# GpSimd clears a small tile, and waits for that write, between the scatters of token rows

## The chip, the cores and the metric

The kernel runs on one core of one Trainium2 chip. The metric is the device time of one execution in microseconds. Five engines work beside each other and are tied by semaphores: TensorE (PE in the rows, PEld for its weight loads), VectorE (DVE), ScalarE (ACT), GpSimd (POOL) and SyncE (SP). Transfers run on 16 DMA engines; a transfer raises its semaphore by 16 when it has landed.

## The reference

A block of a model over 2 x 1024 tokens of 256 numbers each, in float32: an attention with 16 heads and a bias, a second attention with 8 heads, a mixture of experts, and a selection of tokens for a last dense block. What matters here is the mixture of experts, cut to its core (hidden size 256, 8 experts of 128, the best 2 of them per token, a shared expert of 256):

```python
scores = jax.nn.softmax(logits, axis=-1)
topk_w, topk_idx = jax.lax.top_k(scores, 2)
topk_w = topk_w / (topk_w.sum(-1, keepdims=True) + 1e-20)
gp = _leaky(jnp.einsum('th,ehm->etm', x, w_gate))
up = jnp.einsum('th,ehm->etm', x, w_up)
y_all = jnp.einsum('etm,emh->eth', gp * up, w_down)
y_sel = y_all[topk_idx, jnp.arange(T)[:, None], :]
y = (y_sel * topk_w[..., None]).sum(1).reshape(b, s, h)
p = _leaky(hidden_states @ sw_gate) * (hidden_states @ sw_up) @ sw_down
y = y + p
```

## The kernel before

The program is a row of stages, each a block in which every engine has its own instruction list, written out by hand; the order on an engine is the order in the code, and nothing reorders it. The attentions take the first 194 us. The mixture of experts and the last dense block are one stage, in the function `program`, and the change lies in it.

The stage goes like this. The tokens stand in SBUF as 16 tiles `AI` of 128 rows, each row 256 numbers and one more column that holds an index. TensorE computes the router's logits, VectorE (lines 2612 to 2670) the two best experts of each token and, for each of its two picks, a slot: slots are rows of the DRAM tensor `XS`, sorted by expert, in 39 blocks of 128. The slots stand in `SI`.

Then two things run beside each other.

- **The scatters.** GpSimd sends each tile of tokens to its slots in `XS`, one indirect DMA of 128 rows of 1028 bytes a tile: 16 for the first pick (line 2358), 16 for the second (line 2366, in two groups of 8). Ahead of each group of 8 it waits for the first pick's scatters of the same tiles (semaphores `s_g0`), rewrites the index column with an iota (line 2362) and waits for that. SyncE waits until all 32 have landed (`s_g0`, `s_g1`) and then loads the blocks of `XS` into a ring of six buffers `XB` (line 2316).
- **The shared expert.** Eight jobs: TensorE computes gate and up into `psG` and `psU` (`gate_up`, line 2394, 8 matmuls of 512 columns in all, counted twice in the rows as float32 takes two passes), VectorE takes the two through `SA`, `LK` and `HH` (lines 2687, 2688, 2691), and TensorE multiplies `HH` with the down weights into `psY` (`down`, line 2405). TensorE's list is `gate_up(n + 1)`, then six reads of expert numbers from SBUF into registers (line 2443, only from job 1 on, 39 in all), then `down(n)`. VectorE's wait ahead of `SA` is on `gu_done`, which the last matmul of `gate_up` raises; TensorE's wait ahead of `down` is on `hh_done`. After every second job VectorE copies `psY` to `Y` (line 2696).

When the jobs are through and `XB` is in, the 39 blocks follow in a pipeline: TensorE turns the tokens (line 2460), multiplies them with the weights of the block's expert (lines 2470, 2480, 2488), VectorE and ScalarE work between, and GpSimd scatters each block's result to `YS` (line 2374). After that, `YS` is read back, the two picks are weighted and added, and the last dense block ends the program.

Of the kernel before, what the change touches and what calls it, by code (L numbers as in the profile page):

```python
# [12 lines left out]
P = 128  # L13
B, N, D = 2, 1024, 256
TB = N // P
NT = B * TB
# [69 lines left out]
def program(nc, x, bias1, cond, mask, g_in, null_bias, wq1, wkv1, wo1, g_out, wq2T, bq2, wk2T, bk2, wv2T,  # L86
            bv2, gamma, wtT, wgT, w_gate, w_up, w_down, sw_gate, sw_up, sw_down, w_router, w_block, out):
    top = ExitStack()
    with top:
        taken = []  # L90

        def once(name):

            taken.append(name)
            return f"{name}_{taken.count(name)}"

        def tensor(stack, name, shape, dt=F32):
            return stack.enter_context(nc.sbuf_tensor(once(name), shape, dt))
# [6 lines left out]
        def sem(stack, name):  # L105
            sems[0] += 1
            return stack.enter_context(nc.semaphore(name))
# [2043 lines left out]
        with ExitStack() as s3:  # L2151
# [6 lines left out]
            with ExitStack() as st:  # L2158
# [29 lines left out]
                CMP = tensor(st, "CMP", [P, E, NT])  # L2188
                BEF = tensor(st, "BEF", [P, E, E])
                nbk = tensor(st, "nbk", [P, E])  # L2190
                bof = tensor(st, "bof", [P, E])
                SLB = tensor(st, "SLB", [P, NT, E])
                SL = tensor(st, "SL", [P, 2, NT, E])
# [41 lines left out]
                s_ex = sem(st, "s_ex")  # L2235
                s_g0 = [sem(st, f"s_g0{g}") for g in range(2)]
                s_i1 = sem(st, "s_i1")
                s_g1 = sem(st, "s_g1")
                gu_done = sem(st, "gu_done")
                hh_done = sem(st, "hh_done")  # L2240
# [89 lines left out]
                @blk.gpsimd  # L2330
                def _(pool):

                    pool.memset(tri[:, :, :], 1.0).then_inc(s_con, 1)
                    pool.memset(upper[:, :], 1.0).then_inc(s_con, 1)
                    pool.memset(ones[:, :], 1.0).then_inc(s_con, 1)
                    pool.memset(low[:, :], 1.0).then_inc(s_con, 1)
                    pool.memset(one_b[:, :], 1.0).then_inc(s_con, 1)
                    pool.iota(exp_i[:, :], [[1, NT]], base=0, channel_multiplier=0).then_inc(s_con, 1)
                    pool.iota(blk_i[:, :], [[1, NBK]], base=0, channel_multiplier=0).then_inc(s_con, 1)
                    pool.wait_ge(s_con, 7)  # L2340
                    pool.affine_select(out=tri[:, :, :], in_=tri[:, :, :], compare_op=ALU.is_gt, fill=0.0, base=0,
                                       pattern=[[1, E], [-1, E]], channel_multiplier=0).then_inc(s_con, 1)
                    pool.affine_select(out=upper[:, :], in_=upper[:, :], compare_op=ALU.is_gt, fill=0.0, base=0,
                                       pattern=[[1, P]], channel_multiplier=-1).then_inc(s_con, 1)
                    pool.affine_select(out=low[:, :], in_=low[:, :], compare_op=ALU.is_gt, fill=0.0, base=0,
                                       pattern=[[-1, P]], channel_multiplier=1).then_inc(s_con, 1)

                    pool.wait_ge(s_same, 2)
                    pool.affine_select(out=earlier[:, :, :], in_=earlier[:, :, :], compare_op=ALU.is_gt, fill=0.0, base=0,
                                       pattern=[[E, NT], [1, E]], channel_multiplier=-1).then_inc(s_earlier, 1)  # L2350

                    home = AI[:, :, D:D + 1].bitcast(I32)
                    pool.iota(home, [[2 * P, NT], [1, 1]], base=0, channel_multiplier=2).then_inc(s_i1, 1)
                    pool.wait_ge(s_i1, 1)
                    pool.wait_ge(s_pre, 16)
                    pool.wait_ge(s_route, SLOT_IDS)
                    for t in range(NT):
                        pool.indirect_dma_start(XS[:, :], bass.IndirectOffsetOnAxis(ap=SI[:, 0, t:t + 1], axis=0),  # L2358
                                                AI[:, t, :], None).then_inc(s_g0[t // TB], 16)
                    for g in range(2):  # L2360
                        pool.wait_ge(s_g0[g], 16 * TB)
                        pool.iota(home[:, TB * g:TB * g + TB, :], [[2 * P, TB], [1, 1]], base=2 * N * g + 1,
                                  channel_multiplier=2).then_inc(s_i1, 1)
                        pool.wait_ge(s_i1, g + 2)
                        for t in range(TB * g, TB * g + TB):
                            pool.indirect_dma_start(XS[:, :], bass.IndirectOffsetOnAxis(ap=SI[:, 1, t:t + 1], axis=0),  # L2366
                                                    AI[:, t, :], None).then_inc(s_g1, 16)

                    for b in range(NBK):
                        i = b % RING  # L2370
                        pool.wait_ge(s_ib, b + 1)
                        pool.wait_ge(yb_done, b + 1)
                        for n in range(SUB):
                            pool.indirect_dma_start(  # L2374
                                YS[:, :], bass.IndirectOffsetOnAxis(ap=IB[:, b, n:n + 1], axis=0),
                                YB[i][:, n, :], None, bounds_check=2 * NTOK - 1, oob_is_err=False).then_inc(s_ys[i], 16)
# [427 lines left out]
```

## Time and profile before

| what | value |
|---|---|
| device time, median of 3 runs | 422.46 us (413.87 to 424.45) |
| the profiled execution: device time | 415.07 us |
| its span in the trace | 413.4 us |
| busy: TensorE, VectorE, ScalarE, GpSimd | 75%, 50%, 33%, 36% of the span |

The profiled execution is one of its own; its time stands 1.67 us over its span and 7.4 us under the median of the three runs. A row of an engine is an instruction or a run of equal ones: when it started (from the span's start), how long it took, engine, line, operation, the tiles written and read, and in brackets how long the engine had been idle before it and what ended that.

### The profile page before, as it was taken

The numbers are of one execution on the slowest core, as the hardware profiler recorded it, in microseconds if no ns is written. First come the engines' busy times: TensorE is split into PE (matmuls) and PEld (weight loads), VectorE is DVE, ScalarE is ACT, GpSimd is POOL, SyncE is SP. The second block draws the span as 40 slices with busy tenths as digits, with TensorE's granted clock in tenths as the row PEclk, the third lists the DMA queues.
The fourth block names the chain that finished last, engine by engine and source line by source line (L and its number), as shares of the span: only waits on it lengthen the run. The fifth ranks groups of instructions, "written<-read, shape, count | busy, mean of one in ns | idle before, by whom it ended". The sixth has DMA issues, their size and how long they took to land.

```text
span 413.4 us, 5732 instructions
## 1 busy us (share of the span) xinstructions
PE 308.1 (75%) x1625; PEld 210.2 (51%) x1625; DVE 205.8 (50%) x748; ACT 135.7 (33%) x428; POOL 150.3 (36%) x243
## 2 busy tenths in 40 slices
PE   0499999979999778683857960598999994188920
PEld 0246677557856444342524530356888882145810
DVE  0735445334623365772573320555555552577596
ACT  0146777552011466530200000003555552034400
POOL 1309998860020001258017776001566565000000
PEclk9999999999998758977986987699999998569985
DMA  4879920000089000000002222203455430650005
GB/s 123 213 198 288 302 66 2 2 1 2 0 249 247 2 1 2 0 0 10 18 0 102 104 102 102 76 0 89 151 163 165 138 106 28 221 186 0 2 29 175
DMA packets 36185, 37.84 MB, mean 92 GB/s; under 512 B 5423, under 2 KB 31792, under 8 KB 36147
## 3 DMA queue, kind: packets, MB, share of 16 engines
q1 hardware_dynamic: 31762, 28.90, 24.3%
q0 software_dynamic: 3408, 8.41, 5.8%
q8 instruction: 17, 0.28, 0.3%
q10 hardware_dynamic: 976, 0.08, 0.2%
q14 instruction: 22, 0.17, 0.1%
HBM read 21.74 MB, written 16.55 MB: 93 GB/s over the span
## 4 chain that ended last, share of the span: by engine, by line
PE 27%; DVE 11%; another core or an unknown queue 7%; issue 4%; DMA 2%; ACT 1%; POOL 1%; POOLq 0%; DVEq 0%; SPq 0%
PE psU L2470 8%; PE psY L2488 3%; PE psY L2521 2%; PE psG L2460 2%; PE psY L2405 2%; PE psU L2536 2%; PE psU L2394 2%; PE psG L2394 2%; DVE WGU L2759 2%; DVE GT L2738 1%; DVE WGU L2763 1%; DMA YR<-YS 1%; PE psG L2515 1%; DVE HH L2691 1%
## 5 line engine op out<-in xcount | busy, mean ns | idle before, releaser
L2374 POOL DMA_INDIRECT YS<-YB,IB x39 | 38.4, 985 | 54.0 <-DVE IB L2701 30.4
L2470 PE MATMUL psU<-WGU,XT 128*128 x156 | 40.3, 381 | 0.3 <-ACT XT L2576 0.3
L2576 ACT COPY XT<-psG 128x256 f32<-128x256 f32 x39 | 14.6, 377 | 76.9 <-PE psG L2460 76.9
L2405 PE MATMUL psY<-SD,HH 128*128 128x256 f32 x64 | 20.4, 474 | 25.8 <-DVE HH L2691 21.8
L2405 PEld LDWEIGHTS psY<-SD,HH 128*128 128x128 f32 x64 | 14.8, 238 | 32.3 <-DVE HH L2691 15.8
L1194 POOL TENSOR_SCALAR UU<-UU,rs 128x257 f32<-128x257 f32 x32 | 29.9, 933 | 0.0
L1359 ACT ACTIVATE UU<-UU,nm 128x129 f32<-128x129 f32 x64 | 28.4, 453 | 0.7 <-DVE nm L1468 0.7
L2470 PEld LDWEIGHTS psU<-WGU,XT 128*128 128x128 f32 x156 | 26.7, 190 | 2.6 <-issue 0.6
L1468 DVE CUSTOM_DVE_ANT_0 UU<-psS,BI 128x129 f32<-128x129 f32 x64 | 19.1, 356 | 17.5 <-PE psS L1247 17.5
L1193 POOL TENSOR_SCALAR UU<-UU,rs 128x129 f32<-128x129 f32 x32 | 19.7, 615 | 16.7 <-DVE rs L1478 16.6
L2687 DVE TENSOR_SCALAR SA<-psG 128x512 f32<-128x512 f32 x8 | 5.5, 689 | 39.8 <-remote 27.8
L2358 POOL DMA_INDIRECT XS<-AI,SI x16 | 15.6, 978 | 23.8 <-DVE SI L2665 19.2
L2709 DVE TENSOR_SCALAR LK<-psU 128x128 f32<-128x128 f32 x39 | 11.4, 292 | 24.8 <-PE psU L2470 24.7
L2488 PE MATMUL psY<-WD,HT 128*128 x78 | 23.3, 382 | 0.0
L2725 DVE SCALAR_TENSOR_TENSOR Y<-YR,W,Y 128x256 f32<-128x256 f32 x32 | 12.9, 480 | 13.7 <-DMA YR<-YS 13.7
L1486 DVE COPY PT<-psTt 128x384 f32<-128x384 f32 x16 | 8.9, 556 | 20.3 <-PE psTt L1318 20.3
L856 POOL TENSOR_TENSOR T<-Vn,wn 128x128 f32<-128x128 f32 x8 | 3.0, 399 | 43.7 <-DVE wn L952 43.6
L704 PE MATMUL psS<-KE,QE 4*128 4x256 f32 x64 | 11.1, 470 | 10.2 <-DVE nm L929 10.2
L2583 ACT COPY HT<-psY 128x128 f32<-128x128 f32 x39 | 10.4, 266 | 21.6 <-PE psY L2480 21.6
L2366 POOL DMA_INDIRECT XS<-AI,SI x16 | 15.5, 966 | 4.8 <-issue 4.5
L2589 ACT COPY YB<-psY 128x256 f32<-128x256 f32 x39 | 14.5, 373 | 6.7 <-PE psY L2488 6.0
L929 DVE CUSTOM_DVE_ANT_0 UU<-psS,RA,NL 128x256 f32<-128x256 f32 x32 | 13.5, 478 | 5.8 <-ACT RA L797 5.8
(312 smaller groups left out, 711.2 us busy)
## 6 DMA issues: line engine op xcount, KB each, us to landing
XS<-PZ SPq DMA_DIRECT2D x1, 5011.5 KB, 20.8
XB<-XS SPq DMA_DIRECT2D x39, 128.5 KB
YR<-YS SPq DMA_DIRECT2D x4, 1024.0 KB, 5.4
BI<-in_bias SPq DMA_DIRECT2D x4, 512.0 KB, 8.7
out_dram<-WGU SPq DMA_DIRECT2D x4, 512.0 KB, 3.0
X<-in_x SPq DMA_DIRECT2D x2, 768.0 KB, 10.1
BI<-in_bias SPq DMA_DIRECT2D x4, 256.0 KB, 8.1
Wo<-in_wo SPq DMA_DIRECT2D x1, 1024.0 KB, 7.4
```

The source lines that it names most:

```text
L1193: pool.tensor_scalar(U[:, he, 0:W1], U[:, he, 0:W1], rs[:, d, 2 * he:2 * he + 1], None, ALU.mult)
L1194: pool.tensor_scalar(U[:, he, W1:WU], U[:, he, W1:WU], rs[:, d, 2 * he + 1:2 * he + 2], None, ALU.mult).then_inc(n_done, 1)
L1359: act.activation(U[:, he, cols], U[:, he, cols], ACT.Exp, scale=-1.0, bias=nm[:, d, n:n + 1], accum_out=rs[:, d, n:n + 1]).then_inc(exp_do ...
L1468: dve.tensor_tensor_reduce(out=U[:, he, cols], in0=psS[2 * (d % 2) + he][:, cols], in1=BI[:, h, cols], scale=-1.0, scalar=-NEG, op0=ALU.ad ...
L2358: pool.indirect_dma_start(XS[:, :], bass.IndirectOffsetOnAxis(ap=SI[:, 0, t:t + 1], axis=0), AI[:, t, :], None).then_inc(s_g0[t // TB], 16)
L2366: pool.indirect_dma_start(XS[:, :], bass.IndirectOffsetOnAxis(ap=SI[:, 1, t:t + 1], axis=0), AI[:, t, :], None).then_inc(s_g1, 16)
L2374: pool.indirect_dma_start(YS[:, :], bass.IndirectOffsetOnAxis(ap=IB[:, b, n:n + 1], axis=0), YB[i][:, n, :], None, bounds_check=2 * NTOK - ...
L2394: mm = pe.matmul(to[n % 2][:, :], w[:, k, m * P:(m + 1) * P], FT[:, k, c * CH:(c + 1) * CH], start=k == 0, stop=k == KD - 1)
L2405: mm = pe.matmul(psY[c % 2][:, t, :], HH[n % 2][:, t * P:(t + 1) * P], SD[:, m, :], start=m == 0 and t % 2 == 0, stop=m == NS_ - 1, skip_g ...
L2470: mm = pe.matmul(psU[b % 2][:, n * D:(n + 1) * D], XT[b % 2][:, k, n * P:(n + 1) * P], WGU[:, k, bass.ds(which[b], 1), :].rearrange("p a m ...
L2488: mm = pe.matmul(result(b)[:, n * D:(n + 1) * D], HT[b % 2][:, n * P:(n + 1) * P], WD[:, bass.ds(which[b], 1), :].rearrange("p a d -> p (a ...
L2576: act.copy(XT[i % 2][:, :, :], psG[i % 2][:, 0:KD * SLOTS].rearrange("p (k n) -> p k n", k=KD)).then_inc(xt_done, 1)
```

## The change

Between any two of the 32 scatters into `XS`, GpSimd now writes zeros into a tile `pause` of 128x128 that nobody reads, and waits on the semaphore of that write before it issues the next scatter. Where a group of the second pick begins, the memset stands behind the iota and its wait. No other engine's list changes, and no data that anyone reads.

```diff
+                pause = tensor(st, "pause", [P, P])
...
+                s_space = sem(st, "s_space")
...
+                    def spaced(n):
+
+                        pool.memset(pause[:, :], 0.0).then_inc(s_space, 1)
+                        pool.wait_ge(s_space, n + 1)
+
                     home = AI[:, :, D:D + 1].bitcast(I32)
                     pool.iota(home, [[2 * P, NT], [1, 1]], base=0, channel_multiplier=2).then_inc(s_i1, 1)
                     pool.wait_ge(s_i1, 1)
                     pool.wait_ge(s_pre, 16)
                     pool.wait_ge(s_route, SLOT_IDS)
                     for t in range(NT):
+                        if t >= 1:
+                            spaced(t - 1)
                         pool.indirect_dma_start(XS[:, :], bass.IndirectOffsetOnAxis(ap=SI[:, 0, t:t + 1], axis=0),
                                                 AI[:, t, :], None).then_inc(s_g0[t // TB], 16)
                     for g in range(2):
...
                         pool.wait_ge(s_i1, g + 2)
                         for t in range(TB * g, TB * g + TB):
+                            spaced(NT - 1 + t)
                             pool.indirect_dma_start(XS[:, :], bass.IndirectOffsetOnAxis(ap=SI[:, 1, t:t + 1], axis=0),
                                                     AI[:, t, :], None).then_inc(s_g1, 16)
```

On GpSimd, from the end of the router's constants to the blocks' results, the instructions stood like this before (the line, the operation, what is written and read, its size, and how often in a row; `DMA` is a scatter):

```order
L2349 AFFINE_SELECT earlier<-earlier 128x128
L2353 IOTA AI 128x16
L2358 DMA XS<-AI,SI 4992x257 x16
L2362 IOTA AI 128x8
L2366 DMA XS<-AI,SI 4992x257 x8
L2362 IOTA AI 128x8
L2366 DMA XS<-AI,SI 4992x257 x8
L2374 DMA YS<-YB_1,IB 4096x256 x39
```

Now, on the same engine at the end of the first pick's scatters and the start of the second's (the lines are those of the changed file, where the scatters are 2367 and 2376):

```order
L2367 DMA XS<-AI,SI 4992x257
L2356 MEMSET pause 128x128
L2367 DMA XS<-AI,SI 4992x257
L2371 IOTA AI 128x8
L2356 MEMSET pause 128x128
L2376 DMA XS<-AI,SI 4992x257
L2356 MEMSET pause 128x128
L2376 DMA XS<-AI,SI 4992x257
```

No scatter has moved past another instruction; each but the first now has a memset and a wait ahead of it, 31 in all.

## Rows read from the trace of the kernel before

**Rows 1.** The page: the chain by engine, and a group of the costliest (busy | idle).

```profile
PE 27%; DVE 11%; another core or an unknown queue 7%; issue 4%; DMA 2%; ACT 1%; POOL 1%; POOLq 0%; DVEq 0%; SPq 0%
...
L2687 DVE TENSOR_SCALAR SA<-psG 128x512 f32<-128x512 f32 x8 | 5.5, 689 | 39.8 <-remote 27.8 <-issue 6.3 <-PE psU L2394 5.7
```

**Rows 2.** The chain in order of time, 228 to 286 us: start, length, what.

```profile
230.80 8.76 another core or an unknown queue
...
241.73 18.99 another core or an unknown queue
```

**Rows 3.** TensorE in order of time, 219 to 281 us.

```profile
225.61 1.88 PE L2394 MATMUL psU<-FT,SU 128*128 128x512 f32 x4
227.33 1.89 PE L2405 MATMUL psY<-SD,HH 128*128 128x256 f32 x8
...
230.77 1.88 PE L2394 MATMUL psU<-FT,SU 128*128 128x512 f32 x4
232.49 1.89 PE L2405 MATMUL psY<-SD,HH 128*128 128x256 f32 x8
...
235.93 1.88 PE L2394 MATMUL psU<-FT,SU 128*128 128x512 f32 x4
...
274.78 1.89 PE L2405 MATMUL psY<-SD,HH 128*128 128x256 f32 x8
277.18 1.99 PE L2405 MATMUL psY<-SD,HH 128*128 128x256 f32 x8 [0.51 <-DVE HH L2691]
280.54 0.63 PE L2460 MATMUL psG<-ident,XB 128*128 128x128 f32 x4 [1.36 <-issue]
```

**Rows 4.** VectorE in order of time, 227 to 275 us: starts of four jobs.

```profile
227.53 0.69 DVE L2687 TENSOR_SCALAR SA<-psG 128x512 f32<-128x512 f32 x1 [6.28 <-issue]
...
239.58 0.69 DVE L2687 TENSOR_SCALAR SA<-psG 128x512 f32<-128x512 f32 x1 [8.78 <-remote]
...
260.74 0.69 DVE L2687 TENSOR_SCALAR SA<-psG 128x512 f32<-128x512 f32 x1 [19.01 <-remote]
...
269.82 0.69 DVE L2687 TENSOR_SCALAR SA<-psG 128x512 f32<-128x512 f32 x1 [3.77 <-PE psU L2394]
```

**Rows 5.** GpSimd in order of time, 180 to 300 us.

```profile
194.31 0.21 POOL L2334 MEMSET upper<- 128x128 f32 x1
...
215.62 1.21 POOL L2358 DMA_INDIRECT XS<-AI,SI  x1 [19.19 <-DVE SI L2665]
...
234.87 0.96 POOL L2358 DMA_INDIRECT XS<-AI,SI  x1 [0.30 <-issue]
235.84 0.18 POOL L2362 IOTA AI<- 128x8 int32 x1
236.29 0.99 POOL L2366 DMA_INDIRECT XS<-AI,SI  x1 [0.28 <-POOL AI L2362]
...
255.53 0.96 POOL L2366 DMA_INDIRECT XS<-AI,SI  x1 [0.30 <-issue]
```

**Rows 6.** SyncE's transfers in order of time, 256 to 262 us.

```profile
258.10 2.71 SPq L2316 DMA_DIRECT2D XB<-XS  x6
```

**Rows 7.** Transfers from 259 to 260 us: queue, packets, MB; issues and their size.

```profile
q1 hardware_dynamic: 225, 0.21, 78.0%
...
XB<-XS SPq DMA_DIRECT2D x2, 128.5 KB
```

**Rows 8.** Busy us of PE, PEld, DVE, ACT, POOL; TensorE's granted clock; DMA share, GB/s.

```profile
219.30:222.40 3.10, 3.05 (x7) 2.52 (x8) 1.88 (x3) 0.00 (x0) 2.19 (x4) 0.50 0.24 85
222.40:226.80 4.40, 4.40 (x9) 2.11 (x8) 0.00 (x0) 0.00 (x0) 3.48 (x4) 0.72 0.34 120
```

**Rows 9.** All engines in order of time, 299 to 303 us, in the blocks.

```profile
300.37 1.03 PE L2470 MATMUL psU<-WGU,XT 128*128 x4
...
301.43 0.29 DVE L2709 TENSOR_SCALAR LK<-psU 128x128 f32<-128x128 f32 x1 [0.62 <-PE psU L2470]
...
301.55 0.98 POOL L2374 DMA_INDIRECT YS<-YB,IB  x1 [0.64 <-issue]
```

## The prediction

> **What bounds the kernel now.** Begin with the chain that ended last, taken over the whole span. TensorE leads it, as in any kernel of matmuls, but its third name is "another core or an unknown queue" with 7% of 413.4 us, about 29 us, and the group of rows of that page that answers to it is VectorE's first step of a shared-expert job, line 2687, which sat idle 27.8 us for "remote" [rows 1]. There is one core, so this is no other core. The chain by time shows where it lies: two pieces, 8.76 us from 230.80 and 18.99 us from 241.73 [rows 2].
>
> The second view is the order of time on TensorE and on VectorE. Each shared-expert job is a gate-and-up product on TensorE (lines 2394), three steps on VectorE (2687 to 2691) and a down product on TensorE (2405); VectorE waits for the job's last matmul into psU, and for nothing else. In the job whose psU matmuls end at 225.61 + 1.88 = 227.49, VectorE starts at 227.53, 0.04 us later. In the next, they end at 232.65 and VectorE starts at 239.58: 6.9 us late. In the one after that they end at 237.81 and VectorE starts at 260.74: 22.9 us late. And at 269.82 the start is on time again [rows 3, 4]. So TensorE had done its work and the word of it came late, by more and more, and then not at all late.
>
> The third view is GpSimd in the same stretch. Its 32 scatters of token rows into XS run from 215.62, one every 0.96 + 0.30 = 1.26 us, to the last at 255.53 [rows 5]; SyncE sees them all landed and issues the first loads of XB at 258.10 [rows 6]. The late signals lie inside this train of scatters and end 2.6 us after its last landing. Nothing reads XS until then, so the blocks of the routed experts could start when the first XB is in; they start at 280.54, because the shared-expert jobs that stood still have to be finished first [rows 3]. The stage has two chains, the scatters and the shared jobs. The jobs end last, and the scatters seem to be what holds them.
>
> **The memsets and their waits.** The change puts 31 of them on GpSimd: 15 in the first half, 16 in the second (where two stand behind the iota that is there already). Each memset stands behind the scatter before it, and the next scatter waits for it, so none of it can be hidden on GpSimd. Nothing else is queued there until the blocks' own scatters, which wait for results anyway; the one who waits is SyncE, with the XB loads. The trace has no memset in that place, but it has an iota with the same wait: from the scatter at 234.87 through the iota to the scatter at 236.29 it takes 1.42 us, 0.16 more than 1.26. A memset of 128x128 took 0.21 us where that iota took 0.18 [rows 5]. So a gap grows by 0.16 + 0.03 = 0.19 us, the pitch becomes 1.45, and the last scatter comes 31 x 0.19 = 5.9 us later. The bounds are 0.16 (the iota's) and 0.34: the widest idle time between two scatters in this trace is the 0.64 of the YS scatters, against 0.30 [rows 5, 9]. That is 5.0 to 10.5 us. I take 0.19 because it is the same engine with the same kind of wait at the same place. A gain on this engine is excluded, as nothing is taken off it.
>
> **What the wider pitch does to the late signals.** This is the term that decides, and no row has a price for it; it is bounded from rows on either side. At a pitch of 1.26 the first signal is on time 12 us into the train, and the next, due 17.0 us into it, is late. At 0.98 + 0.64 = 1.62, in the blocks, GpSimd scatters tiles of nearly the same size one after the other while TensorE works without a pause, and VectorE takes up psU at 301.43 when it ends at 300.37 + 1.03 = 301.40: on time [rows 9]. So something piles up at 1.26 and doesn't at 1.62. How much piles up can be estimated from how it clears: VectorE moves again at 260.74, 2.6 us after the last landing is seen and 5.2 after the last scatter is issued. If 17 us of scattering leave 2.6 to 5.2 us of arrears, the pitch that leaves none is 1.26 x (1 + 2.6/17) = 1.45 to 1.26 x (1 + 5.2/17) = 1.65. The new pitch is at the lower end of that, so arrears either don't grow or, at the upper end, grow by 1.65/1.45 - 1 = 14% of the time in place of 31%, and reach the same size after 38 us instead of 17, at about 253. Both are good enough, since the jobs need not be perfect: a job costs 5.16 us (227.33 to 232.49). From 232.49 there are four such, to 253.1, and the last two down products with VectorE between took 274.78 to 279.17, 4.4 us; with the 1.36 before the first block they end at 258.9 [rows 3].
>
> **The sum, if the late signals go.** The last scatter starts at 255.53 + 5.9 = 261.4. The XB loads follow 258.10 - 255.53 = 2.57 later, at 264.0 [rows 5, 6]. The first block is in 1.9 us after that: by 260.0 they had moved 0.21 MB, more than one load of 128.5 KB [rows 7]. So the blocks start at 265.9, with the jobs (258.9) done 7 us before; up to 7 us of lateness that remains is free. That is 14.6 us earlier than 280.54. What is given back: TensorE now stands idle ahead of the blocks, and after an idle time of 7 us (before 219.35) its granted clock was 0.50 for 3.1 us and 0.72 for 4.4 [rows 8], which is 3.1 x 0.50 + 4.4 x 0.28 = 2.8 us at full clock. Everything behind the blocks' start keeps its length, as the blocks run at TensorE's pace. 14.6 - 2.8 = 11.8 us, and 415.07 - 11.8 = **403 us**, with 0.34 a gap 408, with no cost of the clock 400. What is late next is the scatters' own train, not the jobs. The median of the three runs (422.46) is 7 us above the profiled execution, and they lie 10.6 us apart; a hold that begins one or two jobs sooner or later would do that (5.16 us a job), and 403 doesn't depend on it.
>
> **Rivals.** First, **the signals stay late.** Then the hold ends when the train ends, 5.9 us later, and the rest follows unchanged: 415.07 + 5.9 = 421.0, and 428.4 from the median; "the same" by the 2% that a measurement of this kernel can tell. For it: the new pitch may still lie below what is needed, as the estimate reaches 1.65; that the train holds TensorE's signals is read from two late starts in one execution. Against it: rows 4 and 9. The Trainium skill speaks for this rival: its page "SBUF — State Buffer", section "Who interferes with whom", says that "PE and ACT never wait on anyone" and that DMAs don't contend with a compute engine. By that rule the scatters can't be what delays TensorE's results, spacing them gives nothing back, and the time is this rival's 421; the 6.9 and 22.9 us of the trace disagree with it as far as they belong to the train.
>
> Second, **slower: GpSimd waits on late signals too.** The memset's own signal would come late in the second half of the train as TensorE's does, and each gap grow not by 0.19 but by 0.34 or more, with the jobs still held: 31 x 0.34 = 10.5, so 425.6, and 433 from the median. It decides from 8.3 us in all, 0.27 a gap. Against it: the iota at 235.84 with its wait lies inside the hold, and the scatter behind it started 0.28 after it ended, released by it [rows 5].
>
> Third, **the change does nothing**: the memset fits into the 0.30 that lie idle between two scatters and the pitch stays 1.26, so nothing is relieved: 415. The iota's 1.42 speaks against it.
>
> **How the numbers follow.** Signals on time: 0.50, at 403 (400 to 408). Signals late as before: 0.33, 420 to 428. Late on GpSimd too: 0.13, 425 and up. Nothing: 0.04. Faster by over 2% is the first, 0.50; within 2% the second and fourth, 0.37; slower 0.13. The range from 399 to 426 takes in the first case and most of the second; the first alone would be 399 to 409.
>
> **What would show it.** Right: in the profile after, scatters into XS at a pitch near 1.45, the last near 261.4; no "remote" idle time at VectorE's line of the shared jobs, and "another core or an unknown queue" nearly gone from the chain; the jobs over by about 259, then TensorE idle until blocks start near 266 at a low clock. Wrong in the main step: two late starts of VectorE remain and the blocks start near 286. Wrong in a size: a pitch over 1.6, or a remnant of the hold that outlasts the XB loads. The prediction fails altogether if the lateness has to do with TensorE's own work in that stretch (it reads 39 expert numbers there) and not with the pitch.

## The result, and the profile after

The changed kernel took 403.59 us (median of 10 runs, 402.19 to 411.95) beside 418.44 us for the kernel before in the same call (10 runs, 413.80 to 424.45). The ratio is 0.9675, with a 95% interval from 0.9614 to 0.9736: faster by 2.6 to 3.9%. The ratio is one of undisturbed executions; the medians are of all, so the two need not agree to the last figure. The profiled execution took 406.70 us with a span of 405.0.

The page of the profile after, the chain and one group (busy | idle). The third name of [rows 1], "another core or an unknown queue", is gone, and so is the group of VectorE's `SA` from the costliest ones. In their place stand GpSimd with 10%, and TensorE's first blocks waiting 9.0 us for the loads of `XB`:

```profile
PE 25%; POOL 10%; DVE 7%; issue 4%; DMA 3%; ACT 1%; POOLq 0%; DVEq 0%; SPq 0%
...
L2470 PE MATMUL psG<-ident,XB 128*128 128x128 f32 x78 | 15.7, 288 | 9.0 <-DMA XB<-XS 9.0
```

GpSimd after, in order of time: the start of the train and its end. These answer to [rows 5]:

```profile
219.35 1.21 POOL L2367 DMA_INDIRECT XS<-AI,SI  x1 [19.18 <-DVE SI L2675]
220.56 0.23 POOL L2356 MEMSET pause<- 128x128 f32 x1
221.07 0.97 POOL L2367 DMA_INDIRECT XS<-AI,SI  x1 [0.28 <-POOL pause L2356]
...
222.53 0.96 POOL L2367 DMA_INDIRECT XS<-AI,SI  x1 [0.28 <-POOL pause L2356]
...
264.97 0.22 POOL L2356 MEMSET pause<- 128x128 f32 x1
265.47 0.97 POOL L2376 DMA_INDIRECT XS<-AI,SI  x1 [0.28 <-POOL pause L2356]
```

The pitch is 222.53 - 221.07 = 1.46 us. The memset lies right behind the scatter, without a pause, and the 0.28 behind it are the idle time that stood between two scatters anyway (0.30 in [rows 5]): the memset's own length is all that a gap costs. From the first scatter to the last it is 265.47 - 219.35 = 46.12 us, against 255.53 - 215.62 = 39.91 before, so 6.2 us more, 31 x 0.20.

VectorE after, two starts of shared-expert jobs, and TensorE after, the psU matmuls of the first of them, the last down product and the first block. They answer to [rows 3, 4]:

```profile
236.45 0.69 DVE L2697 TENSOR_SCALAR SA<-psG 128x512 f32<-128x512 f32 x1 [1.89 <-PE psU L2404]
241.61 0.69 DVE L2697 TENSOR_SCALAR SA<-psG 128x512 f32<-128x512 f32 x1 [3.02 <-PE psU L2404]
```

```profile
234.54 1.88 PE L2404 MATMUL psU<-FT,SU 128*128 128x512 f32 x4
...
259.29 1.99 PE L2415 MATMUL psY<-SD,HH 128*128 128x256 f32 x8 [0.51 <-DVE HH L2701]
270.32 1.09 PE L2470 MATMUL psG<-ident,XB 128*128 128x128 f32 x4 [9.04 <-DMA XB<-XS]
```

psU ends at 234.54 + 1.88 = 236.42 and VectorE starts at 236.45. The other starts are as punctual, 5.16 us apart up to the last at 257.09. The jobs end at 261.28, TensorE then stands still for 9.04 us, and what it waits for is the transfer of `XB`, as the bracket says.

SyncE's transfers after, and the windows around the first block (busy us of PE, PEld, DVE, ACT, POOL, then the granted clock, DMA share, GB/s), which answer to [rows 6, 8]:

```profile
268.08 3.73 SPq L2318 DMA_DIRECT2D XB<-XS  x8
```

```profile
227.00:262.00 35.00, 33.78 (x104) 19.59 (x103) 16.52 (x22) 0.00 (x0) 28.43 (x49) 0.98 0.26 91
262.00:270.30 8.30, 0.00 (x0) 0.01 (x1) 0.56 (x2) 0.00 (x0) 3.60 (x7) 0.75 0.29 100
270.30:276.00 5.70, 5.55 (x17) 4.15 (x18) 1.45 (x7) 1.13 (x4) 0.00 (x0) 0.50 0.51 141
276.00:280.00 4.00, 4.00 (x23) 3.44 (x22) 2.58 (x12) 2.28 (x8) 0.87 (x1) 0.95 0.30 89
```

During the jobs the clock is at its upper level; TensorE's wait takes it down, and the first 5.7 us of the blocks run at 0.50, the lower level of 1.2 GHz.

**Where the time went.** Three lengths add up to the span. From the start to the first scatter: 215.62 before, 219.35 after, 3.73 us longer, in stages that the change doesn't touch. From the first scatter to the first block: 280.54 - 215.62 = 64.92 before, 270.32 - 219.35 = 50.97 after, 13.95 us shorter. From there to the end: 132.86 and 134.68, 1.82 us longer. The sum, -8.4 us, is the difference of the spans (413.4 and 405.0). Without the first stretch it is -13.95 + 1.82 = -12.1 us for this pair of executions; in a second one of the changed kernel (run 12 below) the two stretches come to 51.04 and 132.93, which makes -13.88 + 0.07 = -13.8.

### The profile page after: what moved, and what is told of

The parts are those of the page before. It is cut to its first block, busy times and chain, and to the rows that moved or that the text cites. A ratio compares the mean times of both kernels' runs of the same rounds, so it can differ in the third digit from the quotient of the medians.

```text
span 405.0 us, 5763 instructions
## 1 busy us (share of the span) xinstructions
PE 311.0 (77%) x1625; PEld 212.8 (53%) x1625; DVE 206.1 (51%) x748; ACT 135.7 (34%) x428; POOL 156.8 (39%) x274
## 4 chain that ended last, share of the span: by engine, by line
PE 25%; POOL 10%; DVE 7%; issue 4%; DMA 3%; ACT 1%; POOLq 0%; DVEq 0%; SPq 0%
PE psU L2480 8%; POOL XS L2367 4%; PE psY L2498 4%; POOL XS L2376 4%; PE psY L2531 2%; PE psG L2470 2%; PE psU L2546 2%; POOL pause L2356 2%; DVE WGU L2769 2%; DVE GT L2748 1%; DVE WGU L2773 1%; DMA YR<-YS 1%; PE psY L2490 1%; ACT FT L2604 1%; PE psG L2525 1%
## 5 line engine op out<-in xcount | busy, mean ns | idle before, releaser
L2480 PE MATMUL psU<-WGU,XT 128*128 x156 | 42.2, 394 | 0.1
L2480 PEld LDWEIGHTS psU<-WGU,XT 128*128 128x128 f32 x156 | 27.9, 199 | 2.8 <-issue 0.5
L2415 PE MATMUL psY<-SD,HH 128*128 128x256 f32 x64 | 17.1, 415 | 7.9 <-DVE HH L2701 7.9
L2470 PE MATMUL psG<-ident,XB 128*128 128x128 f32 x78 | 15.7, 288 | 9.0 <-DMA XB<-XS 9.0
L704 PE MATMUL psS<-KE,QE 4*128 4x256 f32 x64 | 13.8, 568 | 10.2 <-DVE nm L929 10.2
L2415 PEld LDWEIGHTS psY<-SD,HH 128*128 128x128 f32 x64 | 13.1, 207 | 12.8 <-issue 10.3
L2470 PEld LDWEIGHTS psG<-ident,XB 128*128 128x128 f32 x78 | 11.4, 148 | 13.5 <-issue 9.8
L2376 POOL DMA_INDIRECT XS<-AI,SI x16 | 15.5, 970 | 4.4 <-POOL pause L2356 2.5
```

Of the source, the lines that this page charges most:

```text
L2415: mm = pe.matmul(psY[c % 2][:, t, :], HH[n % 2][:, t * P:(t + 1) * P], SD[:, m, :], start=m == 0 and t % 2 == 0, stop=m == NS_ - 1, skip_g ...
L2470: mm = pe.transpose(psG[b % 2][:, (k * SUB + n) * P:(k * SUB + n + 1) * P], XB[b % RING][:, n, k * P:(k + 1) * P], ident[:, :])
L2480: mm = pe.matmul(psU[b % 2][:, n * D:(n + 1) * D], XT[b % 2][:, k, n * P:(n + 1) * P], WGU[:, k, bass.ds(which[b], 1), :].rearrange("p a m ...
```

## The experiments

The theory was: the train of scatters, by its pitch, holds back the word that TensorE has finished. Its rivals were that the wait behind each memset does it (and not the time between scatters), that TensorE's reads of expert numbers make the lateness, and later that the bytes or the rows of the scatters do. In the table, lateness is the longest time from the end of a job's psU matmuls to its `SA` (from the third job on, as VectorE comes to the first two only after the router's work; 0.04 us counts as none), and the next column goes from the first scatter's start to the first block's. Both are of the profiled execution of each kernel. The numbering is that of the runs.

| kernel | pitch, us | largest lateness, us | first scatter to first block, us | median, us | ratio to before (95%) |
|---|---|---|---|---|---|
| before | 1.27 | 22.9 | 64.92 | 416.80 to 421.50 by call | |
| the change | 1.46 | none | 50.97 | 403.59 | 0.9675 (0.9614 to 0.9736) |
| 1 memset, no wait for it | 1.35 | 19.9 | 60.82 | 414.97 | 0.9862 (0.974 to 0.9985) |
| 2 reads moved, no memset | 1.27 | 20.2 | 61.05 | 417.67 | 0.9956 (0.9871 to 1.0041) |
| 3 memset of 128x1 | 1.35 | 18.5 | 61.83 | 411.27 | 0.9831 (0.9727 to 0.9936) |
| 4 memset at every second | 1.365 (mean) | 15.5 | 56.87 | 412.08 | 0.9816 (0.9715 to 0.9917) |
| 5 first 12 scatters free | 1.27, then 1.47 | 12.1 | 56.19 | 405.95 | 0.9685 (0.9575 to 0.9795) |
| 6 last 10 scatters free | 1.47, then 1.27 | none | 48.98 | 404.05 | 0.9584 (0.9448 to 0.9721) |
| 7 memset of 128x384 | 1.68 | none | 57.61 | 414.07 | 0.986 (0.9753 to 0.9968) |
| 8 short rows, no memset | 1.26 | 23.2 | 66.72 | 421.08 | 1.0041 (0.9979 to 1.0103) |
| 9 64 scatters of 64 rows | 1.20 | 68.0 | 109.62 | 466.49 | 1.1121 (1.098 to 1.1262) |
| 10 memset of 128x64 | 1.41 | none | 49.25 | 404.50 | 0.972 (0.9617 to 0.9822) |
| 11 as 6 | 1.47, then 1.27 | none | 48.89 | 404.81 | |
| 12 as the change | 1.46 | none | 51.04 | 405.05 | 0.9662 (0.9566 to 0.9759) |

### The wait or the time between scatters: runs 1, 3 and 4

Run 1 keeps the memset and drops the wait of the next scatter; two halves of the tile are used in turn.

```diff
-                        pool.memset(pause[:, :], 0.0).then_inc(s_space, 1)
-                        pool.wait_ge(s_space, n + 1)
+                        if n >= 2:
+                            pool.wait_ge(s_space, n - 1)
+                        pool.memset(pause[:, n % 2, :], 0.0).then_inc(s_space, 1)
```

> The memset stays between the scatters, but the next scatter doesn't wait for it (two halves of a tile in turn; a memset waits for the one two before it, long done). The pitch theory: what counts is the time between scatters. The memset still takes its 0.2 us in GpSimd's queue, so the pitch falls only to 1.40 to 1.46, no late start of VectorE in the shared jobs, and 401 to 404 us. The theory that the wait itself counts (GpSimd has to have finished before it goes on): pitch as said, but late starts like before, and 415 to 425 us.

Run 3 keeps the wait and takes most of the memset away.

```diff
-                        pool.memset(pause[:, :], 0.0).then_inc(s_space, 1)
+                        pool.memset(pause[:, 0:1], 0.0).then_inc(s_space, 1)
```

> The memset writes one column of the tile (128x1) and is waited for as before: a smaller dose of the same. I expect a pitch of about 1.35 (a memset of 128x1 took 0.10 in the trace of before). The pitch theory gives something between: arrears grow at about half the rate of before, so late starts begin late in the train or not at all, first block between 266 and 272, 399 to 406 us. If there must be about 0.5 us between two scatters, late starts as before and 415 to 420 us.

GpSimd of run 1, and then of run 3, in order of time:

```profile
229.37 0.22 POOL L2358 MEMSET pause<- 128x128 f32 x1
229.76 0.97 POOL L2368 DMA_INDIRECT XS<-AI,SI  x1 [0.17 <-issue]
```

```profile
226.71 0.11 POOL L2356 MEMSET pause<- 128x1 f32 x1
227.10 0.96 POOL L2367 DMA_INDIRECT XS<-AI,SI  x1 [0.28 <-POOL pause L2356]
```

Without the wait the idle time behind the memset falls from 0.28 to 0.17, and with the small memset the memset falls from 0.22 to 0.11. Both come to a pitch of 1.35, one with a wait and one without. VectorE of run 1, then of run 3, the first late start:

```profile
253.86 0.69 DVE L2698 TENSOR_SCALAR SA<-psG 128x512 f32<-128x512 f32 x1 [12.94 <-remote]
```

```profile
250.97 0.69 DVE L2697 TENSOR_SCALAR SA<-psG 128x512 f32<-128x512 f32 x1 [11.40 <-remote]
```

They are 10.0 and 8.7 us late (psU ended at 243.84 and 242.26), and the job after that 19.9 and 18.5. The two kernels behave alike, so at this pitch the wait makes no difference; what they share is the time between scatters, and 1.35 is too little of it. A pitch of 1.41 or more without a wait was not run. Run 1 missed what the pitch theory foretold for it (1.40 to 1.46, no late start, 401 to 404 us), and by its time alone it would have gone to the rival; run 3, which has the wait and is late all the same, decides between them. Run 3 was slower than foretold as well (399 to 406 us).

Run 4 puts the change's memset and wait ahead of every second scatter only.

```diff
-                        if t >= 1:
-                            spaced(t - 1)
+                        if t % 2 == 1:
+                            spaced(t // 2)
...
-                            spaced(NT - 1 + t)
+                            if t % 2 == 1:
+                                spaced(NT // 2 + t // 2)
```

> Memset and wait ahead of every second scatter only: mean pitch 1.36, gaps 0.30 and 0.50 in turn. The pitch theory: as with the smaller memset, 399 to 406 us, the same as it within 2 us, since the mean counts. If each single gap of 0.30 lets something pile up that a gap of 0.50 doesn't fully clear: late starts from the second half of the train on, 408 to 418 us.

Its pitch alternates, 1.27 and 1.46, and the mean is near that of runs 1 and 3. Its starts are late by 5.6 us at 249.18 and by 15.5 at 264.16, and its median of 412.08 us is within 1 us of run 3's, as foretold if the mean pitch counts. But the time also lies where the other theory had it (a gap of 0.50 does not fully clear what one of 0.30 lets pile up, 408 to 418 us), and its way to the first block is 5.0 us shorter than run 3's. Run 4 does not tell the two apart.

### TensorE's reads of expert numbers: run 2

The prediction named these as what would make it fail. Run 2 is the kernel before, with the reads moved from the jobs into the blocks.

```diff
-                        read_experts(6 * n)
                         down(n)
-                    read_experts(NBK)
...
+                    read_experts(2)
                     for i in range(NBK + 3):
...
                             wide(i - 1)
+                            read_experts(i + 2)
```

> No memset and no wait; the 39 reads of expert numbers by TensorE leave the shared jobs and go into the blocks, one ahead of each. The pitch theory: the scatters at 1.26 us still hold TensorE's signals; late starts remain, first block at 275 to 290 in the trace, 413 to 425 us. The rival, that the lateness comes from TensorE's reads together with the scatters: no late starts, the jobs end by about 258, first block near 260 (the train is not stretched), and 396 to 401 us if the reads hide in the blocks, up to 20 us more if each read of 0.65 us adds to its block.

VectorE of run 2 in order of time, two starts one after the other:

```profile
238.85 0.69 DVE L2687 TENSOR_SCALAR SA<-psG 128x512 f32<-128x512 f32 x1 [1.89 <-PE psU L2394]
...
261.16 0.69 DVE L2687 TENSOR_SCALAR SA<-psG 128x512 f32<-128x512 f32 x1 [20.16 <-remote]
```

The second was due at 243.97 and is 17.2 us late, without one read in the stretch. The reads are not the cause.

### Which scatters do it: runs 5 and 6

Run 5 leaves the first 12 scatters at the old pitch and spaces the rest.

```diff
-                        if t >= 1:
-                            spaced(t - 1)
+                        if t >= 12:
+                            spaced(t - 12)
...
-                            spaced(NT - 1 + t)
+                            spaced(NT - 12 + t)
```

> As the changed kernel, but the first 12 scatters have no memset among them; 20 memsets stay. The theory of arrears (something piles up while scatters come every 1.27 us and is worked off only at a wider pitch): 15 us at 1.27 bring the pile near the point where the first signal was late, and 1.46 us works off little of it; one or two late starts behind the twelfth scatter, 404 to 412 us. The theory of the pitch of the moment (a signal is late only while scatters come closer than some pitch, and after some 13 of them): no late start, the train 2.4 us shorter, 400 to 402 us.

Run 6 spaces the first 22 and leaves the last 10 as they were.

```diff
-                            spaced(NT - 1 + t)
+                            if t < 6:
+                                spaced(NT - 1 + t)
```

> As the changed kernel, but the last 10 scatters have no memset among them; 21 stay. They begin some 32 us into the train, when the last two or three shared jobs are still to come. Arrears: nothing is piled up by then and ten are too few (in the kernel before the first late signal came after 13), so no late start, the train 2 us shorter, 400 to 402 us. Pitch of the moment without memory: signals due in the last 10 us of the train come late, the jobs end with the train or later, 404 to 410 us.

VectorE of run 5 in order of time, and its TensorE clock in the first blocks (columns as above):

```profile
249.26 0.69 DVE L2697 TENSOR_SCALAR SA<-psG 128x512 f32<-128x512 f32 x1 [9.33 <-remote]
...
257.97 0.69 DVE L2697 TENSOR_SCALAR SA<-psG 128x512 f32<-128x512 f32 x1 [3.11 <-remote]
260.94 0.69 DVE L2697 TENSOR_SCALAR SA<-psG 128x512 f32<-128x512 f32 x1 [0.83 <-remote]
```

```profile
270.00:276.00 6.00, 4.48 (x24) 3.53 (x25) 3.37 (x12) 1.70 (x6) 0.00 (x0) 1.00 0.23 68
```

The twelve dense scatters end at 230.1. The start that was due at 232.00 comes at 237.80, 5.8 us late; the next ones are late by 12.1, 10.9 and 2.4 us, and the one at 265.63 is on time. So what piles up in 14 us of dense scatters acts afterwards, while the scatters already come at 1.47, and takes some 30 us to go. Run 5 loses 5.2 us against the change on the way to the first block, and in these two executions 2.4 of them come back behind it: its jobs run up to the blocks, the clock is still 1.00 there, and the rest takes 403.5 - 271.18 = 132.3 us in place of 134.7.

GpSimd of run 6 where its dense part begins, VectorE's last job, and TensorE's first block:

```profile
249.59 0.97 POOL L2377 DMA_INDIRECT XS<-AI,SI  x1 [0.28 <-issue]
250.87 0.96 POOL L2377 DMA_INDIRECT XS<-AI,SI  x1 [0.30 <-issue]
```

```profile
254.86 0.69 DVE L2698 TENSOR_SCALAR SA<-psG 128x512 f32<-128x512 f32 x1 [1.88 <-issue]
```

```profile
267.25 1.09 PE L2471 MATMUL psG<-ident,XB 128*128 128x128 f32 x4 [8.21 <-DMA XB<-XS]
```

No start is late, as the jobs are over before the dense part has lasted long enough, and the way to the first block is 2.0 us shorter than with the change, 10 gaps of 0.20. The median, 404.05, missed the 400 to 402 us that were foretold.

### More time than needed: run 7

The change with `pause` of 128x384, so that each memset takes 0.43 us.

```diff
-                pause = tensor(st, "pause", [P, P])
+                pause = tensor(st, "pause", [P, 3 * P])
```

> The tile is 128x384, so each memset takes longer (I expect 0.45 to 0.6 us and a pitch of 1.7 to 1.85). Both theories: no late start; the train is what ends last, so each 0.1 us of pitch costs 3.1 us and the kernel takes 403.6 + 31 x 0.3 = 411 to 416 us. If something were still held at 1.46 that a wider pitch frees, it would be less than that.

GpSimd (a scatter, the memset ahead of it began at 226.03) and TensorE of run 7:

```profile
226.74 0.97 POOL L2367 DMA_INDIRECT XS<-AI,SI  x1 [0.28 <-POOL pause L2356]
```

```profile
277.37 1.10 PE L2470 MATMUL psG<-ident,XB 128*128 128x128 f32 x4 [15.57 <-DMA XB<-XS]
```

All starts are punctual, and the first block comes 57.61 us after the first scatter, 6.6 later than with the change: 31 x 0.22 = 6.8. Past the pitch that frees the signals, every tenth of a microsecond is paid in full, 31 times.

### Bytes, rows or scatters: runs 8 and 9

Run 8 is the kernel before with scatters of 65 numbers a row in place of 257.

```diff
-                                                AI[:, t, :], None).then_inc(s_g0[t // TB], 16)
+                                                AI[:, t, 192:D + 1], None).then_inc(s_g0[t // TB], 16)
```

(The second pick's scatters, the loads of `XB` and the shape of `XS` follow, and GpSimd clears the rest of `XB` ahead. The kernel leaves out 192 of each token's 256 numbers, so its output is not the reference's.)

> No memset; the rows scattered to XS are 65 numbers long and not 257 (the first 192 columns of each token are left out and stand as zeros in XB, so the routed experts see cut tokens; the loads of XB are shorter too, and GpSimd clears XB ahead). If the number of scatters and their descriptors does the holding: GpSimd still takes about 0.96 us for each, the pitch stays 1.27, late starts as before, first block near the end of the train plus 20, 410 to 422 us. If the bytes they move do it: no late starts, first block near 262 less the start's shift, 392 to 400 us.

Run 9 is the kernel before with each scatter cut into two of 64 rows. A small transfer brings the upper half of the slots to partition 0 (`SI2`).

```diff
-                        pool.indirect_dma_start(XS[:, :], bass.IndirectOffsetOnAxis(ap=SI[:, 0, t:t + 1], axis=0),
-                                                AI[:, t, :], None).then_inc(s_g0[t // TB], 16)
+                        pool.indirect_dma_start(XS[:, :], bass.IndirectOffsetOnAxis(ap=SI[0:64, 0, t:t + 1], axis=0),
+                                                AI[0:64, t, :], None).then_inc(s_g0[t // TB], 16)
+                    pool.wait_ge(s_si2, 16)
+                    for t in range(NT):
+                        pool.indirect_dma_start(XS[:, :], bass.IndirectOffsetOnAxis(ap=SI2[:, 0, t:t + 1], axis=0),
+                                                AI[64:128, t, :], None).then_inc(s_g0[t // TB], 16)
```

> The kernel before (no memsets), each scatter cut into two of 64 rows: first the lower halves of the 16 tiles, then the upper ones, in the second pick lower and upper in turn, so 64 scatters of 64 rows in place of 32 of 128. If it is the number of rows that a stretch of time holds (102 a microsecond at 128 in 1.26 us were too many, 88 at 128 in 1.46 us were not), and a scatter of 64 rows keeps GpSimd as long as one of 128 did (0.96 us + 0.30), then the rate is 51 rows a microsecond: every start of the shared jobs is on time, the train lasts 64 x 1.26 = 81 us, the blocks start at about 302 and the time is some 437. If it is the number of scatters in a stretch of time, the same pitch of 1.26 gives late starts as before, the first of them 14 to 18 us into the train, and as the train is the longer chain here, the time is again about 437: the starts tell the two apart, not the time. If a scatter of 64 rows takes half as long, the rate of rows stays and that of scatters doubles: rows then foretell lateness as before (415 to 420), scatters foretell much more of it.

GpSimd and VectorE of run 8:

```profile
223.50 0.95 POOL L2362 DMA_INDIRECT XS<-AI,SI  x1 [0.30 <-issue]
```

```profile
245.01 0.69 DVE L2691 TENSOR_SCALAR SA<-psG 128x512 f32<-128x512 f32 x1 [10.38 <-remote]
...
264.80 0.69 DVE L2691 TENSOR_SCALAR SA<-psG 128x512 f32<-128x512 f32 x1 [17.64 <-remote]
```

A quarter of the bytes, the same pitch, and starts that are 8.5 and 23.2 us late (due 236.48 and 241.64): bytes don't count. GpSimd and VectorE of run 9:

```profile
224.93 0.90 POOL L2362 DMA_INDIRECT XS<-AI,SI  x1 [0.30 <-issue]
226.14 0.90 POOL L2362 DMA_INDIRECT XS<-AI,SI  x1 [0.30 <-issue]
...
299.49 0.89 POOL L2376 DMA_INDIRECT XS<-AI,SI  x1 [0.30 <-issue]
```

```profile
271.93 0.69 DVE L2697 TENSOR_SCALAR SA<-psG 128x512 f32<-128x512 f32 x1 [21.18 <-remote]
312.52 0.69 DVE L2697 TENSOR_SCALAR SA<-psG 128x512 f32<-128x512 f32 x1 [38.45 <-remote]
```

A scatter of half the rows takes 0.90 us where one of 128 took 0.96, so the rows of a microsecond fall to 53 from 102. The starts are late all the same, by 32.5 and 68.0 us (due 239.40 and 244.56), and this begins within the first 32 scatters. The rows don't count either; scatters do. Both theories of this run missed its time, 466.49 in place of 437: I took the train to be the longer chain, but the hold outlasted it by 13 us, and four of the eight jobs were still to do when it ended.

### How little is enough, and the last ten again: runs 10 to 12

Run 10 is the change with a memset of half the size.

```diff
-                        pool.memset(pause[:, :], 0.0).then_inc(s_space, 1)
+                        pool.memset(pause[:, 0:64], 0.0).then_inc(s_space, 1)
```

> The change with a memset of 128x64, waited for. The memset of 128x1 made a pitch of 1.36 and left starts late by 11 us, that of 128x128 made 1.46 and left none. This one should take about 0.16 us, pitch about 1.41. If what is needed lies below 1.41: no late start, the train 31 x 0.05 = 1.6 us shorter than the change's, about 402 us. If it lies between 1.41 and 1.46: one or two late starts, by less than the 11 us of pitch 1.36, and 405 to 411 us.

GpSimd, VectorE and TensorE of run 10:

```profile
221.25 0.17 POOL L2356 MEMSET pause<- 128x64 f32 x1
221.69 0.97 POOL L2367 DMA_INDIRECT XS<-AI,SI  x1 [0.28 <-issue]
```

```profile
253.55 0.69 DVE L2697 TENSOR_SCALAR SA<-psG 128x512 f32<-128x512 f32 x1 [1.78 <-PE psU L2404]
```

```profile
265.04 1.18 PE L2470 MATMUL psG<-ident,XB 128*128 128x128 f32 x4 [7.30 <-DMA XB<-XS]
```

At a pitch of 1.41 nothing is late, and the first block comes 49.25 us after the first scatter, 1.7 earlier than with the change (31 x 0.05 = 1.6). The pitch that is needed lies between 1.35 and 1.41.

Run 11 is run 6 once more and run 12 the change once more, beside each other.

> The last 10 scatters free of a memset, a second time and beside the change itself. The lateness needs some 14 us of dense scatters to show, and the last 13 us of the train have none of the shared jobs' starts left behind them, so the jobs stay on time, and 10 gaps x 0.20 us = 2.0 us of the train are gained: 2.0 us less than the change in the same call, about 402. If the first result was luck of its runs, the two are the same within a microsecond.

> The change itself, unaltered, beside the version with the last 10 scatters free: 403 to 404 us, with all starts of the shared jobs on time.

In the trace run 11 gains what was expected: 48.89 us from the first scatter to the first block where run 12 takes 51.04. The medians, 404.81 and 405.05, don't show it; each kernel's runs lie over 10 us apart (398.48 to 408.98, and 401.52 to 412.60). Where that spread comes from the next rows tell: the windows up to 205 us, ahead of the scatters, in run 11 and in run 12 (columns as above), and the first scatter of each.

```profile
0.00:205.00 205.00, 162.78 (x960) 105.04 (x961) 96.39 (x394) 85.61 (x282) 80.41 (x170) 0.93 0.31 87
```

```profile
0.00:205.00 205.00, 165.52 (x918) 106.95 (x919) 92.83 (x380) 83.95 (x279) 80.42 (x170) 0.87 0.31 87
```

```profile
214.32 1.21 POOL L2367 DMA_INDIRECT XS<-AI,SI  x1 [19.13 <-DVE SI L2676]
```

```profile
222.43 1.21 POOL L2367 DMA_INDIRECT XS<-AI,SI  x1 [20.22 <-DVE SI L2675]
```

The granted clock was 0.93 in one execution and 0.87 in the other, in stages where the two have the same code, and the first scatter came 8.1 us later at the lower one. In the kernel before it was 0.92 with the first scatter at 215.62, in the change 0.88 with 219.35. So versions that differ by 2 us are told apart here by the stretch from the first scatter to the first block, and hardly by whole runs.

## Why the prediction came out

| term | predicted | measured |
|---|---|---|
| one gap | 0.19 | 0.20 |
| the train, 31 gaps | +5.9 | +6.2 |
| last scatter to the XB loads | 2.57 | 268.08 - 265.47 = 2.61 |
| XB loads to the first block | 1.9 | 270.32 - 268.08 = 2.24 |
| jobs done before the first block | 7 | 9.04 |
| first scatter to first block, gain | 14.6 | 13.95 |
| given back to the clock | 2.8 | 1.82 (0.07 in run 12) |
| net | 11.8 | 12.1 (13.8 in run 12) |

**The number.** The median of 403.59 beside the 403 that were foretold is partly luck. The 403 were worked out from a profiled execution of 415.07; the medians of the two kernels differ by 14.85 and not by 11.8, and the profiled execution of the change took 406.70, as its first scatter came 3.73 us later.

**The late signals.** This was the step that decided, and it held: with the pitch at 1.46 not one start was late, and "unknown queue" left the chain. The cause it named, the pitch and not TensorE's reads, was argued from two late starts; runs 1 to 5 and 10 now show it. That the signal came late, and not VectorE, the chain shows: its two pieces end at 230.80 + 8.76 = 239.56 and 241.73 + 18.99 = 260.72, where the trace has the rise of `gu_done`, and VectorE starts 0.02 us after each [rows 2, 4]. The size in it was off. The pitch that leaves no arrears was put at 1.45 to 1.65, the change at the lower end of that; it lies between 1.35 and 1.41. The error seems to be in the division. The arrears of 2.6 to 5.2 us that were read at the end of the train had come from all of its 39.91 us, and I divided by the 17 us up to the first late start. Divided by 39.91, the same two rows give 1.26 x 1.065 = 1.34 to 1.26 x 1.13 = 1.42, around what was found; no run tests this reading by itself. Here the mistake cost only confidence: the change was safer than the chance of 0.50 said.

**The gap.** The iota with its wait was the right row to price the memset by: 0.20 against 0.19. Its bound of 0.34 from the YS scatters was not needed.

**The first block.** 2.24 us in place of 1.9. I took the time at which the loads had moved one block's bytes; whether the landing is told later than that, or the loads were slower here, no row separates.

**The clock.** The idle time came out 2 us longer than foretold (9.04 for 7), and the clock as foretold: 0.50 for 5.7 us and 0.95 for 4 us is 5.7 x 0.50 + 4 x 0.05 = some 3 us at full clock, near the 2.8. The end moved by 1.82 only, and not by that much in every execution. These are the first 5.7 us of the blocks in run 12, the same kernel (columns as above):

```profile
273.47:279.17 5.70, 5.57 (x22) 4.22 (x22) 2.14 (x10) 1.71 (x5) 0.00 (x0) 0.68 0.49 145
```

The granted clock is 0.68 there, behind a wait of 10.26 us, and the rest takes 406.4 - 273.47 = 132.93, as long as before. Other kernels with such a wait lie between, in order: the rest took 134.63 and 134.45 at 0.50 (runs 7 and 6), 133.89 at 0.59 (run 11) and 133.46 at 0.61 (run 10). So the term runs from nothing to 1.8 us, by the clock that the first blocks get. That part of the low clock fell into waits that the first blocks have in any case is likely, but no run separates it.

**The spread of the runs.** This side remark missed. The prediction put the 10.6 us between the three runs down to a hold that begins a job sooner or later. The changed kernel has no hold and spreads as much (402.19 to 411.95); the spread goes with the granted clock ahead of the scatters.

**The rivals.** "The signals stay late" fell with the punctual starts. The sentence of the Trainium skill that the prediction set beside it ("SBUF — State Buffer", section "Who interferes with whom": "PE and ACT never wait on anyone") stands there under contention for SBUF's ports, and the prediction stretched it to signals. As a rule on the ports these runs don't speak against it: TensorE's matmuls kept their pace within the hold (1.88 us at 247.01, as ahead of it, both at a granted clock of 1.00). The signals are another matter: with the scatters at 1.27 VectorE got them up to 22.9 us late, at 1.41 at once. "GpSimd waits on late signals too" fell with the 0.28 us that stand behind each memset up to the last one, run 3 included, where TensorE's signals were late at the same time. "The change does nothing" fell with the pitch.

**What stays open** is by what path a scatter holds up TensorE's word. These rows narrow it. The word into TensorE is not held: in run 9, within the hold, VectorE's `HH` ended at 274.07 and TensorE's down product, which waits for it, started at 274.13. Nor is it instructions that come late: between 233.1 and 262 us the queues that fetch them (q8 and q14 on the page) moved nothing in the kernel before. But more than the word is slow on TensorE's side. Each read of an expert number ends in a check; here are the 39 checks before and then after (ns: shortest, median, longest):

```profile
L2443 PEldq SEQ_ASSERT  x39: 3/18/707, 220.0 to 274.7; - x39
```

```profile
L2453 PEldq SEQ_ASSERT  x39: 18/18/32, 223.9 to 257.0; - x39
```

Before, those over 32 ns, all of 0.48 to 0.71 us, begin between 234.14 and 257.05, within the hold. They go with a long hold and don't make the signals late: run 2 has no read there, and in run 3 no check took over 32 ns. And the words come in order and slowly: two that TensorE had ready 5.16 us apart reached VectorE 15.0 us apart in run 3, 21.2 before, and 40.6 in run 9, at pitches of 1.35, 1.27 and 1.20. The Trainium skill ("Perfetto Trace Analysis", section "Tensor Engine Instruction (MATMUL, LD_WEIGHTS)") says that a matmul's end in a profile is worked out from its size, and that its semaphore goes out when PSUM has acknowledged all its bytes. No run here can show whether that acknowledgement or its way to VectorE is what came late. Nor does a run separate what every scatter has, whatever its rows and bytes: GpSimd's instruction, and the 16 by which it raises its semaphore. And every execution here has the trace's records of its instructions; whether these have a part in the hold was not tried.

An estimate fits the ends of the holds. If every scatter, whatever its rows, left something that takes s to clear, one after the other, and the last needs b more, then the kernel before (32 scatters in 39.91 us, hold over 5.21 us after the last) gives 31s - 39.91 + b = 5.21, and run 9 (64 in 76.00, 13.03 after the last) gives 63s - 76.00 + b = 13.03. That is s = 1.37 and b = 2.6. The first lies in the bracket of runs 3 and 10, the second is SyncE's 2.57 of [rows 5, 6], and for run 8 it foretells 5.4 us where 5.6 were measured; for runs 1 and 3 it foretells 2.4 where 3.4 and 3.2 were measured. But such a queue is at most a few microseconds long at any time, and a word that is 20 us late in the middle of the train it does not explain. This part was only argued.

## What to carry to other kernels

When a wait is put down to "remote" or an unknown queue on a kernel of one core, set the end of the work that it waits for beside the start of the waiter: if the work was done long before, look at what another engine does in a dense row at that time, and thin that out rather than speeding up the waiter. The thinning has a point at which it works (here between 1.35 and 1.41 us a scatter), and beyond it each bit is paid in full, so take the least that frees the signals, and only where they are at stake: runs 6 and 10 reach the first block 2.0 and 1.7 us sooner than the change. Arrears that are read at the end of a stretch are better divided by the whole stretch, and runs that spread by 10 us are compared by the stage's own length in the trace.

## What the runs showed of the hardware that was not expected

- Indirect scatters from GpSimd at one every 1.35 us or faster held back TensorE's signals to VectorE, by 18 to 23 us with 32 of them and by up to 68 us with 64 at 1.20; at 1.41 and above nothing was late. Neither the bytes of a scatter (65 or 257 numbers a row) nor its rows (64 or 128) changed that.
- The lateness comes with a delay. The first late signals were due 17.0 us into the train before, and in run 5, after only twelve dense scatters, at the same point; there it went on for some 30 us at a pitch that never makes any by itself.
- A scatter of 64 rows kept GpSimd 0.90 us where one of 128 took 0.96, and rows of 260 bytes cost as much as those of 1028: to split or to shorten the scatters saved GpSimd nothing.
- A memset behind a scatter starts without a pause. The idle time ahead of the next scatter was 0.30 us with nothing between, 0.28 behind a memset that is waited for, and 0.17 behind one that isn't.
- In the hold, TensorE's checks behind its register reads took up to 0.71 us where 0.02 is usual; its matmuls kept their pace at the same clock.
- After a wait of 9 to 10 us, the first 5.7 us of the blocks got 0.50 of the clock in one execution and 0.68 in another of the same kernel, and the rest of the program was 1.8 us shorter in the second.
